# An audio tower on one core: the expert stage unrolled and reordered, with the weights of all sixteen experts rounded ahead of its tiles

**Profile.** How to read it: one execution, slowest core, us unless ns; L and a number is a source line. 1 busy time by engine, 2 the same in 40 slices (tenths; PEclk the granted TensorE clock), 3 DMA queues, 4 the chain that set the end, 5 groups by cost and what they waited for, 6 DMA issues and landing times. The chain is left out here.

```text
span 1330.5 us, 34209 instructions
## 1 busy us (share of the span) xinstructions
PE 1164.8 (88%) x9432; PEld 957.0 (72%) x9433; DVE 1025.8 (77%) x3146; ACT 822.4 (62%) x2605; POOL 681.6 (51%) x996
## 2 busy tenths in 40 slices
PE   5999999999999959999999985277888888888857
PEld 4787877877878748888888874266666666667644
DVE  4888888888888825899999883377888888787844
ACT  3777777777777637888888862355555555555521
POOL 4556555555565532588888888112333333333330
PEclk8999999999999979999999985557999999999979
DMA  6333334334334425666666651353222232332339
GB/s 219 151 145 153 155 146 172 141 141 178 146 142 166 139 63 144 151 161 171 166 173 164 173 141 57 115 160 120 84 84 84 84 85 85 87 85 84 84 113 394
DMA packets 182476, 183.10 MB, mean 138 GB/s; under 512 B 83909, under 2 KB 162327, under 8 KB 177096
## 3 DMA queue, kind: packets, MB, share of 16 engines
q1 hardware_dynamic: 168968, 154.33, 37.1%
q0 software_dynamic: 13376, 27.17, 5.8%
HBM read 73.06 MB, written 108.37 MB: 136 GB/s over the span
## 5 line engine op out<-in xcount | busy, mean ns | idle before, releaser
L1788 POOL DMA_INDIRECT expert_out<-e_y,e_target x144 | 146.8, 1020 | 295.3 <-ACT e_weight L1644 225.4
L684 POOL TENSOR_SCALAR p_p<-p_p,p_inv 128x256 f32<-128x256 f32 x384 | 194.6, 528 | 2.0
L471 ACT ACTIVATE p_p<-p_psS,p_negmax 128x256 f32<-128x256 f32 x384 | 176.8, 474 | 7.8 <-DVE p_negmax L570 7.7
L1581 PE MATMUL e_psF<-e_w,e_x_high 128*128 x432 | 144.1, 389 | 37.7 <-DVE e_x_low L1728 25.2
L1651 ACT ACTIVATE e_sig<-e_glu 128x192 f32<-128x192 f32 x144 | 52.4, 364 | 193.3 <-DVE e_glu L1736 193.3
L1419 POOL DMA_INDIRECT slot_rows<-l_row,l_sloti x128 | 144.4, 1128 | 31.6 <-issue 29.9
L570 DVE TENSOR_REDUCE p_negmax<-p_psS 128x2 f32<-128x512 f32 x192 | 122.9, 681 | 25.1 <-PE p_psS L376 25.0
L1581 PEld LDWEIGHTS e_psF<-e_w,e_x_high 128*128 128x128 f32 x432 | 76.2, 200 | 65.2 <-issue 65.0
L1581 PE MATMUL e_psY<-e_w,e_act_high 128*128 x432 | 105.8, 316 | 12.9 <-issue 6.3
L682 POOL TENSOR_TENSOR p_idle<-p_inv 128x1 f32<-128x1 f32 x64 | 12.5, 195 | 199.2 <-DVE p_inv L578 199.2
L392 PE MATMUL p_psT<-ident,p_p 128*128 128x128 f32 x768 | 109.4, 279 | 1.8 <-ACT p_pT L492 1.7
(11 more groups left out here) (181 smaller groups left out, 3510.1 us busy)
## 6 DMA issues: line engine op xcount, KB each, us to landing
slot_rows<-p_blank SPq DMA_DIRECT2D x33, 1568.0 KB, 5.7
rel_scratch<-l_sq SPq DMA_DIRECT2D x64, 384.0 KB
e_row<-slot_rows SPq DMA_DIRECT2D x144, 96.0 KB, 1.9
l_bias<-rel_scratch SPq DMA_DIRECT2D x128, 96.0 KB
c_part<-expert_out SPq DMA_DIRECT2D x8, 1536.0 KB, 17.2
e_w_raw<-in_w SPq DMA_DIRECT2D x16, 576.0 KB, 3.7
p_x<-in_xT SPq DMA_DIRECT2D x32, 256.0 KB, 2.7
p_x<-in_xT SPq DMA_DIRECT2D x64, 128.0 KB, 2.9
```

What stands on the lines that cost most here:

```text
L471: last = nc.scalar.activation(p[:, b, j, :], psS[u][:, g, :], ACT.Exp, bias=negmax[:, b, j:j + 1], scale=1.0, accum_out=total[:, b, j:j + 1])
L684: last = nc.gpsimd.tensor_scalar(p[:, b, j, :], p[:, b, j, :], inv[:, b, j:j + 1], 1.0, ALU.mult, ALU.mult)
L1581: last = nc.tensor.matmul(dst, lhsT, weights(m, k), start=q == 0, stop=q == len(parts) - 1)
L1788: nc.gpsimd.indirect_dma_start(places[:, :], bass.IndirectOffsetOnAxis(target[:, k.n:k.n + 1], 0), y[:, k.ring, :], None).then_inc(s_sent[ ...
```

**Starting point.**

- median of 3 runs: 1332.29 us
- profiled execution, its own time: 1332.25 us
- its span in the profile: 1330.5 us
- granted TensorE clock, mean over the span: 0.933
- busy share: TensorE / VectorE / ScalarE / GpSimd: 88 / 77 / 62 / 51%
- GpSimd, scatter of slot rows (line 1419): 128 stores, 144.4 us, mean 1128 ns
- GpSimd, scatter of expert rows (line 1788): 144 stores, 146.8 us, mean 1020 ns

**Reference program.**

```python
def _L0_ffn_ref(x, scale, gate_w, gate_b, w1, b1, w2, b2):
    E, K, I = (16, 4, 192)
    ALPHA, LIMIT, EPS = (1.702, 7.0, 1e-05)
    def _swiglu(h):
        x_glu, x_lin = jnp.split(h, 2, axis=-1)
        x_glu = jnp.minimum(x_glu, LIMIT)
        x_lin = jnp.clip(x_lin, -LIMIT, LIMIT)
        return x_glu * jax.nn.sigmoid(ALPHA * x_glu) * (x_lin + 1.0)
    t = xf * jax.lax.rsqrt(jnp.mean(xf * xf, axis=-1, keepdims=True) + EPS) * scale
    g = t @ gate_w.T + gate_b
    vals, idx = jax.lax.top_k(g, K)
    w = jax.nn.softmax(vals, axis=-1) / K
    full_w = jnp.zeros((T, E), jnp.float32).at[jnp.arange(T)[:, None], idx].set(w)
    h = jnp.einsum('th,ehf->tef', t, w1) + b1
    h = _swiglu(h)
    y = jnp.einsum('tei,eih->teh', h, w2) + b2
    out = jnp.einsum('teh,te->th', y, full_w) * K
    return x + out.astype(x.dtype).reshape(Bx, Sx, Hx)
h = _L0_tok_ref(x, ...)
h = h + _L0_attn_ref(_layernorm(h, axis=-1), ...)
h = h + _L0_ffn_ref(_layernorm(h, axis=-1), ...)
```

**Patch.** The loops of the expert block are unrolled in Python, and the turns are reordered so that each engine mostly works on tiles that the others finished a turn earlier. Per tile, VectorE clamps only the linear half (with the one added to the bias beforehand, and the limits moved by one); the gate's clamp is folded into the product, and the sigmoid reads PSUM and is limited by `SIG_MOST` afterwards. TensorE reads one expert number per tile. Row buffers grow from four to six. The weights of all sixteen experts are split before the first tile's turn (`EARLY = 16`), through six staging places, four of which lie in the room of the last two experts' weights. The scatters of the last four tiles of the local attention (`LATE = 4`, 16 stores) move to the start of the expert block. The preparation of the biases moves into the turns of the pooled attention, and the final sum moves into the expert block.

```diff
+LATE = 4
 RAW = 2
+STAGED = 6
+EARLY = 16
+RING = 6
+WIDE = 256 + ROW - D
 ALPHA, LIMIT, EPS = 1.702, 7.0, 1e-5
+SIG_MOST = 1 / (1 + math.exp(-ALPHA * LIMIT))
...
-                pool.wait_ge(s_wvh, 2)
-                nc.gpsimd.tensor_tensor(ebs[:, 1, :], eb[:, :], ebs[:, 0, :].bitcast(F32), ALU.subtract)\
-                  .then_inc(s_ebl, 1)
-                pool.wait_ge(s_ebl, 1)
-                nc.gpsimd.dma_start(biases.rearrange("m e n -> e m n"), ebs[:, :, :]).then_inc(s_ebw, 16)
-                pool.wait_ge(s_ebw, 16)
...
+                    if c == 4:
+                        pool.wait_ge(s_eb, 16)
+                        nc.gpsimd.tensor_scalar(eb[:, I:2 * I], eb[:, I:2 * I], 1.0, 1.0, ALU.mult, ALU.add)\
+                          .then_inc(s_eb1, 1)
+                    if c == 10:
+                        pool.wait_ge(s_wvh, 2)
+                        nc.gpsimd.tensor_tensor(ebs[:, 1, :], eb[:, :], ebs[:, 0, :].bitcast(F32), ALU.subtract)\
+                          .then_inc(s_ebl, 1)
+                        pool.wait_ge(s_ebl, 1)
+                        nc.gpsimd.dma_start(biases.rearrange("m e n -> e m n"), ebs[:, :, :]).then_inc(ew.biased, 16)
+
...
                 def send_row(n, j):
-                    if not here(n):
+                    if not 0 <= n < NT - LATE:
                         return
                     if j == 0:
                         pool.wait_ge(s_entry, n + 1)
                         pool.wait_ge(s_slot, n + 1)
-                    nc.gpsimd.indirect_dma_start(slots[:, :], bass.IndirectOffsetOnAxis(sloti[:, n, j:j + 1], 0),
-                                                 row[:, n % KEEP, j, :], None).then_inc(s_sc[n % KEEP], 16)
-
-                for c in range(NT + 11):
+                    sr.send(n, j)
+
+                for c in range(NT + 9):
...
-    def load(self, sp, n):
-        sp.dma_start(self.raw[:, n % RAW, :, :], self.a["w12"][n]).then_inc(self.raw_in[n % RAW], 16)
...
+    def load(self, sp, n, place):
+        sp.dma_start(place, self.a["w12"][n]).then_inc(self.raw_in[staged(n)], 16)
+
+
+def staged(n):
+
+    return n % STAGED if n < E - 2 else n - (E - 2)
...
+                def load_raw(n):
+                    free = max((m for m in range(n) if staged(m) == staged(n)), default=-1)
+                    wait(sp, s_wl, 2 * (free + 1))
+                    ew.load(sp, n, raw(n))
+
+                for n in range(RAW, E):
+                    load_raw(n)
                 sp.wait_ge(s_base, 1)
+                sr.wait_landed(sp)
...
-                    wait(sp, s_x, k - 3)
-                    wait(sp, s_kept, 2 * (k - 3))
-                    part = bass.ds(first_slot[k % 8], 128)
-                    sp.dma_start(x[:, k % 4, 0:D], slots[part, 0:D]).then_inc(s_in[k % 4], 16)
-                    sp.dma_start(x[:, k % 4, D:260], slots[part, 128:ROW]).then_inc(s_in[k % 4], 16)
-                    n = k - 1
-                    if RAW <= n < E:
-                        sp.wait_ge(s_wl, 2 * (n - RAW + 1))
-                        ew.load(sp, n)
+                    wait(sp, s_x, k - RING + 1)
+                    wait(sp, s_kept, 2 * (k - RING + 1))
+                    of_tile = bass.ds(first_slot[k % 8], 128)
+                    sp.dma_start(x[:, k % RING, 0:D], slots[of_tile, 0:D]).then_inc(s_in[k % RING], 16)
+                    sp.dma_start(x[:, k % RING, D:WIDE], slots[of_tile, 128:ROW]).then_inc(s_in[k % RING], 16)
+
...
-                def load_experts(i):
-
-                    _, values = nc.values_load_multi_w_load_instructions(
-                        own[0:1, bass.ds(i.n, 8)], engines=[mybir.EngineType.PE], min_val=0, max_val=E - 1,
+                def load_expert(k):
+
+                    if not here(k):
+                        return
+                    expert[k] = nc.values_load(
+                        own[0:1, k:k + 1], engines=[mybir.EngineType.PE], min_val=0, max_val=E - 1,
                         skip_runtime_bounds_check_because="a count of true comparisons, at least 0, limited to E - 1 on the chip")
-                    for d, value in enumerate(values):
-                        expert[i.c - 4 + d] = value
...
+                def chain(dst, high, low, low_done, weights):
+
+                    nc.tensor.matmul(dst, high[:, 0:128], weights(0, 128), start=True, stop=False)
+                    nc.tensor.matmul(dst, high[:, 0:128], weights(3, 128), start=False, stop=False)
+                    nc.tensor.matmul(dst, high[:, 128:256], weights(1, 128), start=False, stop=False)
+                    pe.wait_ge(*low_done)
+                    nc.tensor.matmul(dst, low[:, 0:128], weights(0, 128), start=False, stop=False)
+                    return nc.tensor.matmul(dst, low[0:66, 128:256], weights(2, 66), start=False, stop=True)
+
+                def first(k):
+                    if not here(k):
+                        return
+                    if k < E:
+                        pe.wait_ge(s_wl, 2 * (k + 1))
+                    if k == E - 2:
+                        pe.wait_ge(s_bw, 32)
+                    pe.wait_ge(s_xh, k + 1)
+                    wait(pe, s_sig, k - 1)
+                    chain(psF[k % 2][:, 0:2 * I], xh[:, k % 2, :], xl[:, k % 2, :], (s_xl, k + 1),
+                          lambda m, n: w[0:n, bass.ds(expert[k], 1), m, 0:2 * I]).then_inc(s_f, 1)
...
+                for c in range(NTILE + 6):
+                    transpose_a(c - 5)
+                    first(c - 2)
+                    load_expert(c - 1)
+                    transpose_x(c)
+                    second(c - 6)
...
-                def body(i):
-                    if i.c % 4 == 0 and (i.r is not None or i.c < NTILE):
-                        load_experts(i)
-                    transpose_x(i + 1)
-                    first(i)
-                    transpose_a(i - 2)
-                    second(i - 3)
-
-                pe.wait_ge(s_bw, 16)
-                march(pe, body, E, 1, 3)
...
                 def round_w(n):
                     if not 0 <= n < E:
                         return
-                    act.wait_ge(ew.raw_in[n % RAW], 16 * (n // RAW + 1))
-                    nc.scalar.activation(w[:, n, 0:2, :], ew.raw[:, n % RAW, :, :], ACT.Copy).then_inc(s_wh, 1)
-                    nc.scalar.activation(w[0:64, n, 2, :], ew.raw[0:64, n % RAW, 1, :], ACT.Copy).then_inc(s_wh, 1)
+                    act.wait_ge(ew.raw_in[staged(n)], 16 * nth_staged(n))
+                    if n == E - 2:
+                        act.wait_ge(s_wl, 2 * n)
+                    nc.scalar.activation(w[:, n, 0:2, :], raw(n), ACT.Copy).then_inc(s_wh, 1)
+                    nc.scalar.activation(w[0:64, n, 2, :], raw(n)[0:64, 1, :], ACT.Copy).then_inc(s_wh, 1)
...
                 def sigmoid(k):
-                    if not k.on():
-                        return
-                    act.wait_ge(s_glu, k.n + 1)
-                    wait(act, s_act, k.n - 1)
-                    nc.scalar.activation(sig[:, k.par, :], glu[:, k.par, :], ACT.Sigmoid, scale=ALPHA)\
-                       .then_inc(s_sig, 1)
+                    if not here(k):
+                        return
+                    act.wait_ge(s_part, k + 1)
+                    wait(act, s_act, k - 1)
+                    nc.scalar.activation(sig[:, k % 2, :], psF[k % 2][:, 0:I], ACT.Sigmoid, scale=ALPHA)\
+                      .then_inc(s_sig, 1)
...
-                def body(i):
-                    if i.r is None and i.c >= 0:
-                        round_w(i.c + RAW)
-                    high_x(i + 1)
-                    sigmoid(i)
-                    high_a(i - 2)
-                    weigh(i - 3)
-
-                round_w(0)
-                for n in range(1, RAW):
...
+                nc.scalar.activation(dull[:, :], ident[0:1, 0:1], ACT.Sigmoid)
+                for n in range(EARLY):
                     round_w(n)
-                march(act, body, E, 1, 3)
+                for c in range(NTILE + 7):
+                    sigmoid(c - 4)
+                    high_x(c - 1)
+                    weigh(c - 7)
+                    high_a(c - 5)
+
...
-                low_w(0)
-                for n in range(1, RAW):
+                for n in range(EARLY):
                     low_w(n)
...
                 def clamp(k):
-                    if not k.on():
-                        return
-                    dve.wait_ge(s_f, k.n + 1)
-                    wait(dve, s_sig, k.n - 1)
-                    nc.vector.tensor_scalar(glu[:, k.par, :], psF[k.par][:, 0:I], LIMIT, None, ALU.min)\
-                      .then_inc(s_glu, 1)
-                    nc.vector.tensor_scalar(lin[:, k.par, :], psF[k.par][:, I:2 * I], -LIMIT, LIMIT,
+
+                    if not here(k):
+                        return
+                    dve.wait_ge(s_f, k + 1)
+                    nc.vector.tensor_scalar(lin[:, k % 2, :], psF[k % 2][:, I:2 * I], 1 - LIMIT, 1 + LIMIT,
```

(142 more changed lines are left out.)

268 lines of the change are left out of this document (126 added, 142 removed).

**Predicted.** TensorE was to bound the turns at 2.15 us: first tile near 862, 325 us for 151 turns and 15 for the clock give 1202; with a 46 us end less 3, and 4 off for bias work, span 1241, time 1243 us, range 1212 to 1285.

**Outcome.** New time over old: 0.8925, so faster.

The changed kernel takes 1189.01 us (median of 4 runs, 1188.37 to 1191.13), against 1332.51 us before: ratio 0.8925, 95% interval 0.8909 to 0.894, 143.5 us less. The forecast of 1243 us had the direction right and its range, 1212 to 1285 us, did not hold the time.

A forecast was written before the change was run, and what follows sets the result against it.

The forecast's parts named there:

- the length of the new turn: Expert block: TensorE becomes the limit at an estimated 2.15 us a turn; about 151 turns make 325 us.
- Register reads: Expert block, rival: per-tile reads stall TensorE 1.1 us each, turn about 3.0, time about 1371 us; any slowdown over 0.2%: 0.05.
- The cold clock: First tiles of the expert block: a cold TensorE clock adds some 15 us.
- 1.95 us a tile: VectorE in the expert block: activation wait gone and one clamp (0.26 us) removed, leaving about 1.95 us.
- The start and the splitting ahead: Expert block start: begins near 825; splitting 28 us plus some 9 for loads and staging; first tile near 862.
- Moving the 16 scatters behind the local attention: End of local attention: 16 stores of about 1.3 us move behind the block's start, from 841.08 to near 825.
- The end: Behind the last tile: stays 46 us, less about 3 for the removed block boundary.
- the earlier bias work: Bias preparation moved earlier: about 4 us off the time.
- The first turns of the kernel before: Kernel before, expert block: first sixteen tiles take about 4.9 us each, as VectorE and ScalarE also split weights.

**Why the time fell by more than forecast.**

**Main cause of the outcome.** The order of the turns. Before, VectorE waited in each turn for the high activations, which ScalarE could only make after the sigmoid of the tile on which VectorE had just worked. In the new order each engine mostly takes tiles whose inputs another engine finished a turn earlier. With only the order put back, the changed kernel takes 1290.1 us instead of 1189.0, and VectorE waits 0.67 us a tile again; with only the order (and unrolled loops, which alone give 11 us) the kernel before falls from 1332.3 to 1224.3 us. By the whole change, the turn goes from 2.71 to 1.86 us, which is 111 us over 131 turns, and twelve turns at the start go from 4.63 to 1.86 us, 33 us more. The order's part of this is read from the kernel before with only the order and unrolled loops: its first thirteen turns take 3.34 us each and the later ones 1.97. What is left to 1.86 us is the work of the removed clamp (16.6 us when it is put back) and of the weights split ahead of the tiles (13.4 us when fourteen experts are split in the turns again).

**Instructions taken in order.** The Trainium skill's page "Perfetto Trace Analysis", section "Tensor Engine Instruction (MATMUL, LD_WEIGHTS)", says that VectorE, ScalarE and GpSimd take their instructions strictly in order. The trace agrees: in the kernel before VectorE stood 36.6 us ahead of one instruction over 73 tiles, the low part of the activations, although the products behind it had their inputs, and the wait vanished (0.6 us over 108 tiles) when that instruction was given a place at which ScalarE had made its input a turn before.

**The step that failed: the length of the new turn.** The forecast took TensorE to be the limit at an estimated 2.15 us a turn, and 151 turns, 325 us; from the first transpose at 862.7 to the last scatter at 1143.3 us it is 280.6 us, 1.86 a turn, 44 us less. TensorE was rightly named as the limit, but its work was mis-sized. The nearest row was its busy time in the kernel before, 169.27 us over 73 tiles, 2.32 each. The busy time of a pipelined engine that is kept waiting holds the run-out of each group of matmuls, which the next instruction covers when there is one. The timeline of the kernel after shows it (start, duration, instruction):

```profile
1001.19 0.34 PE L1658 MATMUL e_psF<-e_w,e_x_high 128*128 x1
...
1001.36 0.34 PE L1659 MATMUL e_psF<-e_w,e_x_high 128*128 x1
...
1001.54 0.33 PE L1661 MATMUL e_psF<-e_w,e_x_low 128*128 x1
...
1001.71 0.34 PE L1662 MATMUL e_psF<-e_w,e_x_low 66*128 x1
...
1001.89 0.27 PE L1652 MATMUL e_psX<-ident,e_row 128*128 128x128 f32 x1
```

Each matmul of the first chain lasts 0.34 us and the next starts 0.17 or 0.18 us after it. The profile models the ends of matmuls, so the starts are what was measured. In the kernel before, the last matmul of a second chain started at 1102.17 us and counted with its whole 0.27 us, as the next came only at 1103.42; in the kernel after, the next starts 0.12 us after it. So a part of each standstill is counted as work. That these parts make the whole 0.46 us between 2.32 and 1.86 was not added up. Reading starts in the kernel before, done only afterwards and on one tile, gives the right size: there the tile from 1104.82 us (start of its second transposes) ran 0.13 us to the second chain, 0.62 to the next transposes, 0.14 to the first chain and 0.96 to the transposes after it, 1.85 us in all. The Trainium skill's page "TensorE: Matmul & The Clock Gate", section "Step-by-step: what each phase is for", says that the run-out of one matmul overlaps the fill of the next, so that a stream costs less per matmul than an isolated one. By that, the trace agrees: 0.17 us from start to start against 0.34 us of duration.

**Register reads.** The strongest way to a slower kernel was that a read of an expert number, now one a tile, would stall TensorE 1.1 us each time and make 1371 us. No such stall exists. The read stands between a tile's first chain and the next transposes, and in the lines above the transpose starts at 1001.89, 0.18 us after the last matmul of the chain at 1001.71, as far as the matmuls within the chain are apart; the gap ahead of the transposes is 1.2 us over 102 tiles. (That TensorE is busy 199.8 of 200 us would not show it: with the gate's clamp put back it reads 200.00 at a turn of 1.97 us.) The stall before cost little as well: with the loops merely unrolled, the reads still eight at a time, the kernel took 1320.7 us, 11 us less and not 35, and the gap ahead of the transposes fell from 20.9 to 9.5 us in 200 us.

**The cold clock.** The forecast added 15 us for it. Busy time and clock by stretch, first of the kernel after, then of the kernel before (PE, PEld, DVE, ACT, POOL busy, granted clock, DMA share, GB/s):

```profile
855.00:860.00 5.00, 3.33 (x12) 2.85 (x12) 2.19 (x3) 1.55 (x3) 0.00 (x0) 0.54 0.57 167
860.00:865.00 5.00, 1.70 (x6) 1.04 (x7) 2.51 (x4) 3.89 (x10) 0.00 (x0) 0.80 0.72 199
...
868.00:869.00 1.00, 1.00 (x5) 0.91 (x4) 0.45 (x2) 0.34 (x3) 0.00 (x0) 0.50 0.24 56
869.00:870.00 1.00, 1.00 (x6) 1.00 (x5) 0.81 (x3) 0.42 (x3) 0.00 (x0) 0.60 0.50 109
870.00:872.00 2.00, 2.00 (x16) 1.93 (x15) 1.97 (x10) 1.43 (x8) 0.00 (x0) 1.00 0.30 68
```

```profile
870.00:895.00 25.00, 19.65 (x75) 17.19 (x74) 19.02 (x57) 15.09 (x40) 5.35 (x5) 0.50 0.52 164
...
900.00:910.00 10.00, 6.09 (x30) 5.03 (x28) 7.62 (x23) 6.04 (x16) 2.13 (x2) 0.83 0.55 167
```

In the kernel after, TensorE ran twelve matmuls from 855.5 to 858.8 us, then nothing until 862.7. Its granted clock was 0.50 (1.2 GHz) up to 859 and 1.00 (2.4 GHz) from 860 to 862, while it stood still; it fell back to 0.50 at 863. From 866 TensorE works almost without a gap, and the clock is 1.00 from 870 us. So the tiles ran at the lower level for some 6.5 us, from 863 to 869.5. There a chain's matmuls start 0.32 us apart instead of 0.17, so the clock cost at most about 3 us (an estimate), not 15, and the 1.86 us a turn already hold it. In the kernel before, with gaps in each turn, the clock was 0.50 from 870 to 895 us and 0.83 on average from 900 to 910. At either level VectorE finished 23 instructions in 10 us, so the clock did not set those turns. The Trainium skill's page "TensorE: Matmul & The Clock Gate", section "What's actually happening", says that the clock is held low by default and that activity releases it. By that, the trace of the kernel after agrees: 1.00 followed the twelve matmuls and again the unbroken work from 866 us, and 0.50 followed the standstill between them.

**VectorE.** It was put at 1.95 us a tile and needs 1.78. Its time in the kernel before held short stops of its own: the product with the sigmoid started 0.38 us after the product it needs (1101.35 and 1101.73 us), but only 0.27 us after the one ahead of it in the kernel after (1000.84 and 1001.11 us), where it needs a result of the turn before. That is 0.11 of the 0.17 us; the rest was not read. VectorE matters, as it is only 0.1 us below TensorE: with the gate's clamp as a separate instruction a turn takes 1.97 us and the kernel 1205.6 us, 16.6 more.

**The start and the splitting ahead.** The first tile was forecast at 862 us, "not earlier than before", and its first transpose comes at 862.7. That is later than before: in the kernel before it came at 848.15. The first output is only 1.9 us later all the same, as the first turns are short now. The block begins at 828.5, not at the forecast's 825. From there the splits take until 865.5, 37 us, as forecast (28 us of ScalarE's work and 9 for loads and staging). Loads stand in the chain of waits of the kernel after (start, duration, what):

```profile
835.98 7.79 DMA e_w_raw<-in_w
...
847.18 7.12 DMA e_w_raw<-in_w
...
857.67 4.51 DMA e_w_raw<-in_w
```

These are 19.4 us of that chain; ScalarE itself stood 6.7 us for the loads. The DMA engines are fully taken only for part of it (share 1.04, 405 GB/s at 840 to 850 us; 0.57 at 855 to 860). Splitting ahead still gains 13.4 us over splitting fourteen experts in the turns (1202.4 us), because ScalarE and VectorE have little else to do before the last scattered rows land, at about 855 us: without it the first output came only 1.8 us earlier. Moving the 16 scatters behind the local attention was put at 16 us for the start of the block. With these scatters alone put back the block began at 836.5 instead of 828.5, so they moved it by 8.0 us, and the time was 1194.0 us, so they are worth 5.0. The other 4.6 us, from 841.1 to 836.5, are what the moved bias work and the rest of the change gave.

**The end.** From the last scatter to the end it was 46.6 us and is 1186.8 - 1143.3 = 43.5 us; the 3 us forecast for the block boundary are there. The two terms that missed, 44 us for the turns and 15 for the clock, make 59 us. The forecast also took off 4 us for the earlier bias work, which show neither in the first tile nor in the end, and these two came about 1 us late; so the span is 54 us below the forecast of 1241.

**The first turns of the kernel before.** The forecast read 4.9 us for each of the first sixteen tiles. By the starts of the outputs it is 4.63 us over the first twelve turns. No term of its sum used this figure.

**What to carry to other kernels.**

On engines that work in order, look for the one instruction ahead of which the limiting engine stands in every turn, and reorder the engines so that it comes a turn or more behind its producer: here the new order of all three engines was worth about 100 us, more than the rest of the change together. Size TensorE's part of the new turn by the distance from start to start in the densest stretch of the old trace, not by busy time, which holds the run-out of each matmul group. Once the waits are gone the next engine can stand close behind, and then a removed instruction is worth only the distance between the two: here 0.11 us a turn for a clamp of 0.27.

**What the hardware showed unexpectedly.**

Between the last GpSimd instruction of the local attention and the expert block, GpSimd's queue was held by one drain, an instruction at the line that opens and closes the block. It took 9.46 us in the kernel after, in which no DMA moved until the block began, against 2.91 us in the kernel before and 9.21 us with the scatters put back (there it began at 827.0, beneath scatters still being issued, so that less of it showed). From the same view of that line, the kernel after, the kernel with the scatters put back, and then the kernel before:

```profile
L830 POOLq DRAIN  x1: 9464/9464/9464, 818.8 to 818.8; - x1
```

```profile
L830 POOLq DRAIN  x1: 9211/9211/9211, 827.0 to 827.0; - x1
```

```profile
L819 POOLq DRAIN  x1: 2910/2910/2910, 837.9 to 837.9; - x1
```

Why it lasts three times as long was not tried, and stays open. The last instruction of the local attention ended at 819.1 us, so a drain as short as before would have let the expert block begin some 6.5 us sooner, by estimate.
